# Router and expert choice one step sooner, and unused products on TensorE in its waits

## The chip, the cores and the metric

The kernel runs on one core of a Trainium2 chip. The metric is device time in microseconds from one launch. A core has TensorE (PE, matrix products and transposes into PSUM), VectorE (DVE), ScalarE (ACT), GpSimd (POOL, which also issues the indirect DMAs) and SyncE (SP, which issues the others). Each engine works through its own list in order; lists are tied together by semaphores only.

## The reference

Input x and ctx are (8, 256, 256): batch, token, feature. Two layers, each added to its input:

```
q = layernorm(x);  k = v = ctx;  8 heads of 32
ig, fg = [q,k,v] @ gate weights + bias          (per token and head)
log_D[s,t] = cumsum(log_sigmoid(fg))[s] - cumsum(...)[t] + ig[t]   for t <= s
C = (q k^T / sqrt(32)) * exp(log_D - rowmax);  h = C v / (max(|sum C|, exp(-rowmax)) + 1e-6)
x1 = x + layernorm(h) * ln_scale

xf = layernorm(x1);  logits = xf @ Wr + br;  top 2 of 8 experts, softmax of the two logits
an expert takes the first 512 tokens that chose it, in token order
out = x1 + sum over the two experts of gate * (gelu(xf @ W1[e] + b1[e]) @ W2[e] + b2[e])
```

## The kernel before, in words

All of it is written out by hand, engine by engine, in one block; the order in the text is the order on the engine. There is no planner.

**Opening and gate chain.** x and ctx come in four groups of four 128-token tiles. TensorE turns each tile (`turn`, L923 to L925), multiplies with the gate weights (`gate_product`, L934) and turns the gates back (`gate_turn`, L944). Then comes a chain of small steps that involves every engine: log sigmoid (ScalarE, VectorE), cumulative sum by two products (L976, L978), `acol` (VectorE), its transposes (L983), a running minimum as a scan (L700), its transposes (L987), the scores of unit 0, `mtok`, a product that spreads a reference row (L993), and the factors `qfac` and `kfac`. The minimum and `a` are each split into three bf16 parts, by VectorE and POOL, and SP sends these with six DMAs into `rows_l` and `rows_r`. TensorE's `log_decay(0)` waits for them (`rows_in`). Between these steps VectorE and ScalarE split the weights of expert 0 into a high and a low part (`first_low`, `first_high`).

**Attention, in steps.** A unit is half a batch, 128 tokens; there are 16 units (`UNITS`) and 21 steps. `batch_at(step, lag)` gives the batch whose turn it is at a step with a lag, and the parity of the lag says whether this is in even or in odd steps. The lags before are: 0 state product, 1 product with the state (`ps_f`), 2 heads joined and their layernorm (`earlier_keys`, `heads_joined`), 3 x1 and its statistics (`x1_of`), 4 normalised `row` on ScalarE and its four transposes on TensorE (L1074), 5 copy `rowT`, router product (L1055) and `routing` on VectorE, 6 ranks on TensorE (L1046, L1048), `slots_of` on VectorE and `scatter` on POOL (L420). In each step TensorE does `attend(step - 1)`, `scores(step)`, `log_decay(step + 1)`, `turn_back(step - 1)`, and VectorE begins with `cmat = scores * decay` (L831), for which `scores` must be done; `scores` of the next unit waits for that `cmat`, as the scores have one buffer.

**Choice of experts.** `routing(b)` adds the bias, takes the two largest logits and their indices, makes `hot` (one-hot), `sel` (their sum) and the running counts `before`; then it signals `picked`, on which TensorE's ranks and ScalarE's `gexp` wait. The rank of a token is a strictly triangular product with `sel` plus a product of ones with `before`. `slots_of(b)` makes slot numbers and the gates, signals `placed`, and POOL scatters the normalised rows, with token number and gates, into `slots` in DRAM, four indirect DMAs a batch.

**Experts.** When all scatters have landed, SP loads the rows of expert 0 in four pieces, TensorE turns them (`turn_slots`), ScalarE and VectorE make `x_hi` and `x_lo`, and TensorE does `hidden` (L1116) and `output` (L1133) for 8 experts by 8 blocks in three products each, expert after expert without a gap; VectorE adds the results, POOL gathers and scatters the output rows.

## Time and profile before

| | us |
|---|---|
| median of 3 runs (lowest, highest) | 374.29 (373.77, 374.59) |
| the profiled execution | 373.96 |
| its span, first to last instruction | 372.2 |
| TensorE busy in the span | 302.1 (81%) |
| VectorE busy | 237.4 (64%) |
| ScalarE busy | 195.6 (53%) |
| POOL busy | 202.8 (54%) |
| mean granted TensorE clock | 0.919 of 2.4 GHz |

The attention ends, and the last scatter is issued, at about 163 us; the first expert product starts at 170.66 us and the last result is added at 360.7 us. A busy share is a mean over stages with different limits, so the table alone says nothing of what a change in one stage is worth. The granted clock has two levels, 1.00 (2.4 GHz) and 0.50 (1.2 GHz); a window with a value between holds a passage from one to the other.

### The profile page before, as it was taken

What the parts mean: (1) busy time and instruction counts of PE and PEld (TensorE: products, weight loads), DVE (VectorE), ACT (ScalarE), POOL (GpSimd) and SP (SyncE); (2) the same over time, 40 slices, a digit from 0 to 9 for tenths busy, and PEclk for the clock granted to TensorE, in tenths of its full rate; (3) what the DMA queues carried; (4) which work ended last, traced back from release to release, by engine and by line L of the source; (5) the groups of instructions that cost most, each with busy time, mean ns of one, the idle gap of its engine ahead of it and who ended that gap; (6) DMA issues with size and microseconds to landing.
All of it is one profiled execution on the core that took longest, in us unless ns stands there. A gap on an engine that the chain in (4) does not pass through costs nothing.

```text
span 372.2 us, 6391 instructions
## 1 busy us (share of the span) xinstructions
PE 302.1 (81%) x2161; PEld 255.8 (69%) x2161; DVE 237.4 (64%) x633; ACT 195.6 (53%) x373; POOL 202.8 (54%) x272
## 2 busy tenths in 40 slices
PE   0696589898978762308999999999999999999970
PEld 0564357676666641306999998999989999998960
DVE  6751757999888998403665676765667656675320
ACT  1346556674676530303666665666656566665500
POOL 3460621337655574652833584855948559485670
PEclk9999569999999996555999999999999999999995
DMA  6940292002202212726535543455534542000110
GB/s 194 352 157 2 72 341 69 30 30 86 87 30 69 76 66 80 232 71 236 169 87 178 163 150 123 141 168 170 154 123 143 157 160 75 21 23 14 50 56 14
DMA packets 34248, 43.00 MB, mean 116 GB/s; under 512 B 4354, under 2 KB 27600, under 8 KB 34088
## 3 DMA queue, kind: packets, MB, share of 16 engines
q1 hardware_dynamic: 28648, 32.84, 27.9%
q0 software_dynamic: 4608, 9.53, 7.5%
q10 hardware_dynamic: 960, 0.23, 0.4%
q8 instruction: 17, 0.28, 0.3%
q14 instruction: 15, 0.12, 0.1%
HBM read 30.71 MB, written 14.81 MB: 122 GB/s over the span
## 4 chain that ended last, share of the span: by engine, by line
PE 60%; DVE 15%; issue 6%; POOL 6%; DMA 5%; ACT 3%; SPq 1%; POOLq 0%; DVEq 0%; ACTq 0%
PE ps_s L1116 25%; PE ps_a L1133 11%; PE ps_f L1133 5%; PE ps_o L1133 5%; DMA x_all<-in_x_dram 3%; POOL slots L420 3%; DVE cmat L831 3%; PE ps_x L1095 2%; PE ps_a L1147 2%; DVE x_all L811 1%; PE ps_f L944 1%; PE ps_o L1020 1%; PE ps_s L956 1%; DVE stat L795 1%; ACT row L574 1%
## 5 line engine op out<-in xcount | busy, mean ns | idle before, releaser
L888 DVE TENSOR_TENSOR w_lo<-w_raw,w_hi 128x512 fp32r<-128x512 f32 x56 | 44.7, 798 | 57.3 <-ACT w_hi L622 57.2
L616 ACT ACTIVATE g_f<-ps_s,b_cols 128x512 f32<-128x512 f32 x64 | 44.1, 688 | 63.5 <-PE ps_s L1116 63.2
L895 DVE TENSOR_TENSOR g_lo<-g_f,g_hi 128x512 fp32r<-128x512 f32 x64 | 50.8, 794 | 5.1 <-ACT g_hi L626 5.1
L1116 PE MATMUL ps_s<-x_hi,w_hi 128*128 128x512 f32 x128 | 52.1, 407 | 0.7 <-DVE x_lo L852 0.7
L481 POOL DMA_INDIRECT out_dram<-res,token x32 | 33.7, 1052 | 33.2 <-DVE res L879 26.4
L1116 PE MATMUL ps_s<-x_hi,w_lo 128*128 128x512 f32 x128 | 51.3, 401 | 0.0
L1116 PE MATMUL ps_s<-x_lo,w_hi 128*128 128x512 f32 x128 | 51.3, 400 | 0.0
L471 POOL DMA_INDIRECT acc<-out_dram,token x32 | 34.0, 1063 | 27.3 <-DMA out_dram<-res,token 19.0
L420 POOL DMA_INDIRECT slots<-row,slot_i x32 | 32.5, 1017 | 29.8 <-DVE row L738 22.9
L626 ACT ACTIVATE g_hi<-g_f 128x512 fp32r<-128x512 f32 x64 | 39.8, 622 | 0.3
L622 ACT ACTIVATE w_hi<-w_raw 128x512 fp32r<-128x512 f32 x56 | 34.8, 622 | 0.0
L476 POOL TENSOR_TENSOR acc<-acc,bias_w 128x256 f32<-128x256 f32 x32 | 33.0, 1058 | 0.2
L1133 PE MATMUL ps_a<-w_lo,g_hi 128*128 128x256 f32 x112 | 31.7, 283 | 0.0
L1133 PE MATMUL ps_a<-w_hi,g_hi 128*128 128x256 f32 x112 | 31.6, 282 | 0.0
L1133 PE MATMUL ps_a<-w_hi,g_lo 128*128 128x256 f32 x112 | 31.6, 282 | 0.0
L461 POOL TENSOR_SCALAR bias_w<-b_b,gate_w 128x256 f32<-128x256 f32 x32 | 22.5, 716 | 14.5 <-DMA b_b<-in_L_ffn_b_dram 9.3
L1116 PEld LDWEIGHTS ps_s<-x_lo,w_hi 128*128 128x128 f32 x128 | 24.6, 192 | 5.8
L1116 PEld LDWEIGHTS ps_s<-x_hi,w_hi 128*128 128x128 f32 x128 | 24.8, 194 | 4.3 <-issue 1.1
L1116 PEld LDWEIGHTS ps_s<-x_hi,w_lo 128*128 128x128 f32 x128 | 24.7, 193 | 3.4
L831 DVE TENSOR_TENSOR cmat<-ps_s,decay 128x1024 f32<-128x1024 f32 x16 | 19.6, 1224 | 7.2 <-PE ps_s L956 6.2
L1133 PEld LDWEIGHTS ps_a<-w_hi,g_hi 128*128 128x128 f32 x112 | 21.1, 188 | 2.7
L1133 PEld LDWEIGHTS ps_a<-w_lo,g_hi 128*128 128x128 f32 x112 | 21.1, 188 | 2.1
(214 smaller groups left out, 741.0 us busy)
## 6 DMA issues: line engine op xcount, KB each, us to landing
w_raw<-in_L_ffn_W_dram SPq DMA_DIRECT2D x64, 256.0 KB, 2.9
slots<-pad_row SPq DMA_DIRECT2D x1, 4160.0 KB, 15.6
xg<-slots SPq DMA_DIRECT2D x7, 520.0 KB, 3.9
x_all<-in_x_dram SPq DMA_DIRECT2D x4, 512.0 KB, 9.4
c_all<-in_ctx_dram SPq DMA_DIRECT2D x4, 512.0 KB, 9.9
out_dram<-x_all SPq DMA_DIRECT2D x8, 256.0 KB, 2.2
b_b<-in_L_ffn_b_dram SPq DMA_DIRECT2D x1, 1024.0 KB, 6.4
xg<-slots SPq DMA_DIRECT2D x4, 130.0 KB, 2.2
```

The source lines that it names most:

```text
L420: nc.gpsimd.indirect_dma_start(slots, bass.IndirectOffsetOnAxis(ap=slot_i[:, b % 2, c:c + 1], axis=0), row[:, b % ROWS, i, :], None, bound ...
L471: nc.gpsimd.indirect_dma_start(acc[:, t, :], None, out_rows, bass.IndirectOffsetOnAxis(ap=token[:, e % 3, t:t + 1], axis=0), bounds_check= ...
L476: nc.gpsimd.tensor_tensor(acc[:, t, :], acc[:, t, :], bias_w[:, t, :], ALU.add).then_inc(acc_ready, 1)
L481: nc.gpsimd.indirect_dma_start(out_rows, bass.IndirectOffsetOnAxis(ap=token[:, e % 3, t:t + 1], axis=0), res[:, t, :], None, bounds_check= ...
L616: nc.scalar.activation(g_f[:, g % 3, :], ps_s[:, (g % 2) * CAP:(g % 2 + 1) * CAP], ACT.Gelu, bias=b1_cols[:, g:g + 1]).then_inc(gelu_done, 1)
L622: nc.scalar.activation(w_hi[(e + 1) % 2][:, j, :], w_raw[:, j, :], ACT.Copy).then_inc(w_hi_ready, 1)
L626: nc.scalar.activation(g_hi[:, g % HJ, :], g_f[:, g % 3, :], ACT.Copy).then_inc(g_hi_ready, 1)
L831: nc.vector.tensor_tensor(cmat[:, u % 2, :], ps_s[:, :], decay[:, u % 2, :], ALU.mult).then_inc(c_ready, 1)
L888: nc.vector.tensor_tensor(w_lo[(e + 1) % 2][:, j, :], w_raw[:, j, :], w_hi[(e + 1) % 2][:, j, :].bitcast(F32), ALU.subtract).then_inc(w_lo ...
L895: nc.vector.tensor_tensor(g_lo[:, g % HJ, :], g_f[:, g % 3, :], g_hi[:, g % HJ, :].bitcast(F32), ALU.subtract).then_inc(g_lo_ready, 1)
L1116: last = mm(bank, a, b[:, s, k, :], start=(n == 0), stop=(n == 3 * KC - 1))
L1133: last = mm(out_bank(t), a[:, g % HJ, cols], b, start=(j == 0 and n == 0), stop=(j == HJ - 1 and n == 2))
```

## The change

Four edits. (1) Router and choice go from lag 5 to lag 4, ranks, slots and scatters from lag 6 to lag 5; there are 20 steps instead of 21. So `routing` is now in the even steps, behind `heads_joined`, and `slots_of` in the odd ones, behind `x1_of`. On TensorE the transposes of `row` stand ahead of the state product and the router product behind it, in the same step; on ScalarE the copy `rowT` stands behind `decay_exp`. (2) POOL issues all four scatters of a batch together in the odd step, except for batch 5, whose second half comes a step later. (3) `picked` is signalled after `sel`, a new semaphore `counted` after the sums; the rank of the second half takes its first half's counts by one product more. (4) `keep_clock(n, bank)` issues n products of 128 rows by 512 columns in bf16 whose result nobody reads; it is called in the gate chain and in `log_decay(0)` (6, 3, 6, 5, 4), in the steps from 16 on (4, 4, 2, 8 and 14 or 4), and, 34 of them, after the last `placed`.

```diff
--- before.py
+++ after.py
@@ -231,7 +231,7 @@
         row_turned, rowT_ready = sem("row_turned"), sem("rowT_ready")
-        ranked = sem("ranked")
+        ranked, counted = sem("ranked"), sem("counted")
         router_done, picked, gexp_ready, placed = sem("router_done"), sem("picked"), sem("gexp_ready"), sem("placed")
@@ -247,7 +247,7 @@
         UNITS = NT
-        STEPS = UNITS + 5
+        STEPS = UNITS + 4
         NSMALL = 8
@@ -436,16 +436,14 @@
                     last.then_inc(x1_rstd, 1)
-                if step == UNITS + 1:
-                    scatter(5, [1])
-                if (b := batch_at(step, 6)) is not None:
-                    scatter(b, [0])
+                if (b := batch_at(step, 5)) is not None:
+                    scatter(b, [0] if step == UNITS - 1 else range(2))
                 if (b := batch_at(step, 2)) is not None:
...
                     nc.gpsimd.tensor_tensor(rs_h[:, :], rs_h[:, :], eps_half[:, 0:2], ALU.pow).then_inc(h_rstd, 1)
-                if (b := batch_at(step, 6)) is not None and b != 5:
-                    scatter(b, [1])
+                if step == UNITS:
+                    scatter(5, [1])
@@ -556,11 +554,6 @@
             for step in range(STEPS):
-                if (b := batch_at(step, 5)) is not None:
-                    act.wait_ge(row_turned, b + 1)
-                    if b >= 1:
-                        act.wait_ge(router_done, b)
-                    nc.scalar.activation(rowT[:, :, :], ps_r.rearrange("p (k s) -> p k s", k=KC), ACT.Copy).then_inc(rowT_ready, 1)
                 if 0 <= step - 1 < UNITS:
@@ -576,10 +569,15 @@
                     diag_queries(step + 1)
-                if (b := batch_at(step, 6)) is not None and b <= 5:
+                if (b := batch_at(step, 5)) is not None and b <= 5:
                     pair_exp(b)
...
                     decay_exp(step + 1)
+                if (b := batch_at(step, 4)) is not None:
+                    act.wait_ge(row_turned, b + 1)
+                    if b >= 1:
+                        act.wait_ge(router_done, b)
+                    nc.scalar.activation(rowT[:, :, :], ps_r.rearrange("p (k s) -> p k s", k=KC), ACT.Copy).then_inc(rowT_ready, 1)
                 if (b := batch_at(step, 0)) is not None:
@@ -595,7 +593,7 @@
                                          ).then_inc(o_taken[0], 1)
-                if (b := batch_at(step, 5)) is not None and b >= 6:
+                if (b := batch_at(step, 4)) is not None and b >= 6:
                     pair_exp(b)
@@ -757,10 +755,11 @@
                     dve.wait_ge(ranked, b)
-                link(nc.vector.tensor_tensor(sel[:, :, :], hot[:, b % 2, :, 0, :], hot[:, b % 2, :, 1, :], ALU.add))
+                nc.vector.tensor_tensor(sel[:, :, :], hot[:, b % 2, :, 0, :], hot[:, b % 2, :, 1, :], ALU.add).then_inc(picked, 1)
+                dve.wait_ge(picked, b + 1)
                 link(nc.vector.tensor_tensor(before[:, 2 * b + 1, :], before[:, 2 * b, :], sel[:, 0, :], ALU.add))
                 nc.vector.tensor_tensor(before[:, 2 * b + 2, :], before[:, 2 * b + 1, :], sel[:, 1, :], ALU.add
-                                        ).then_inc(picked, 1)
+                                        ).then_inc(counted, 1)
@@ -831,13 +830,13 @@
                     earlier_keys(b)
-                if (b := batch_at(step, 6)) is not None:
-                    slots_of(b)
                 if (b := batch_at(step, 2)) is not None:
...
                 if (b := batch_at(step, 5)) is not None:
+                    slots_of(b)
+                if (b := batch_at(step, 4)) is not None:
                     routing(b)
@@ -906,6 +905,11 @@
+            def keep_clock(n, bank):
+                for _ in range(n):
+                    mm(bank, identb[:, :], mask[:, :], start=True, stop=True, skip_group_check=True)
             def turn_weights():
@@ -971,17 +975,20 @@
             gate_turn(NG - 1)
+            pe.wait_ge(consts, 2)
+            keep_clock(6, ps_s[:, 0:512])
             pe.wait_ge(logf_ready, 1)
-            pe.wait_ge(consts, 2)
             mm(ps_t[:, 0:NT * NH], tri[:, :], logf[:, :, :].rearrange("p t h -> p (t h)"), start=True, stop=False,
...
                skip_group_check=True).then_inc(csum_done, 1)
+            keep_clock(3, ps_s[:, 0:512])
             pe.wait_ge(acol_ready, 1)
...
             last.then_inc(a_turned, 1)
+            keep_clock(6, ps_s[:, 0:512])
             pe.wait_ge(m_scanned, 1)
@@ -989,6 +996,7 @@
+            keep_clock(5, ps_a[:, 512:1024])
             pe.wait_ge(mtok_ready, 1)
@@ -997,6 +1005,7 @@
                     pe.wait_ge(exps_in, 1)
+                    keep_clock(4, ps_a[:, 0:512])
                     pe.wait_ge(rows_in, 96)
@@ -1038,23 +1047,36 @@
                     log_decay(step + 1)
+                if step == UNITS:
+                    keep_clock(4, ps_s[:, 0:512])
                 if 0 <= step - 1 < UNITS:
                     turn_back(step - 1)
-                if (b := batch_at(step, 6)) is not None:
+                if step == UNITS:
+                    keep_clock(4, ps_s[:, 0:512])
+                if (b := batch_at(step, 4)) is not None:
+                    pe.wait_ge(row_ready, b + 1)
+                    if b >= 1:
+                        pe.wait_ge(hot_ranked, b)
+                    for k in range(KC):
+                        for i in range(2):
+                            last = nc.tensor.transpose(ps_r[:, (2 * k + i) * P:(2 * k + i + 1) * P],
+                                                       row[:, b % ROWS, i, k * P:(k + 1) * P], ident[:, :])
+                    last.then_inc(row_turned, 1)
+                    if step >= UNITS:
+                        keep_clock(2, ps_s[:, 0:512])
+                if (b := batch_at(step, 5)) is not None:
                     pe.wait_ge(picked, b + 1)
+                    if b >= 1:
+                        pe.wait_ge(counted, b)
                     for i in range(2):
-                        mm(ps_r[:, 64 + i * E:64 + (i + 1) * E], stri[:, :], sel[:, i, :], start=True, stop=False,
-                           skip_group_check=True)
-                        last = mm(ps_r[:, 64 + i * E:64 + (i + 1) * E], ones_b[:, :], before[:, 2 * b + i, :], start=False,
-                                  stop=True, skip_group_check=True)
+                        at = ps_r[:, 64 + i * E:64 + (i + 1) * E]
+                        mm(at, stri[:, :], sel[:, i, :], start=True, stop=False, skip_group_check=True)
+                        if i == 1:
+                            mm(at, ones_b[:, :], sel[:, 0, :], start=False, stop=False, skip_group_check=True)
+                        last = mm(at, ones_b[:, :], before[:, 2 * b, :], start=False, stop=True, skip_group_check=True)
                     last.then_inc(ranked, 1)
-                if (b := batch_at(step, 5)) is not None:
-                    pe.wait_ge(rowT_ready, b + 1)
-                    for i in range(2):
-                        for k in range(KC):
-                            last = mm(ps_r[:, i * E:(i + 1) * E], rowT[:, k, i * P:(i + 1) * P], wr_sb[:, k, :],
-                                      start=(k == 0), stop=(k == KC - 1), skip_group_check=True)
-                    last.then_inc(router_done, 1)
+                    if step >= UNITS:
+                        keep_clock(8, ps_s[:, 0:512])
                 if (b := batch_at(step, 0)) is not None:
@@ -1066,14 +1088,14 @@
                 if (b := batch_at(step, 4)) is not None:
-                    pe.wait_ge(row_ready, b + 1)
-                    if b >= 1:
-                        pe.wait_ge(hot_ranked, b)
-                    for k in range(KC):
-                        for i in range(2):
-                            last = nc.tensor.transpose(ps_r[:, (2 * k + i) * P:(2 * k + i + 1) * P],
-                                                       row[:, b % ROWS, i, k * P:(k + 1) * P], ident[:, :])
-                    last.then_inc(row_turned, 1)
+                    pe.wait_ge(rowT_ready, b + 1)
+                    for i in range(2):
+                        for k in range(KC):
+                            last = mm(ps_r[:, i * E:(i + 1) * E], rowT[:, k, i * P:(i + 1) * P], wr_sb[:, k, :],
+                                      start=(k == 0), stop=(k == KC - 1), skip_group_check=True)
+                    last.then_inc(router_done, 1)
+                    if step >= UNITS:
+                        keep_clock(14 if b == NBATCH - 2 else 4, ps_s[:, 0:512])
                 if (b := batch_at(step, 1)) is not None:
@@ -1148,6 +1170,8 @@
+            pe.wait_ge(placed, NBATCH)
+            keep_clock(34, ps_s[:, 0:512])
             turn_slots(0)
```

## Rows read from the trace of the kernel before

**Rows 1.** windows (from:to, length, busy time of each engine, granted clock, DMA share, GB/s)

```profile
35.00:36.00 1.00, 0.00 (x0) 0.00 (x0) 0.58 (x2) 0.32 (x2) 0.00 (x0) 0.91 0.00 0
140.00:142.00 2.00, 1.31 (x10) 1.07 (x9) 1.72 (x10) 0.60 (x1) 0.59 (x1) 0.91 0.00 0
```

**Rows 2.** timeline of TensorE (start, length, instruction, count, [idle before <- releaser])

```profile
36.68 0.80 PE L976 MATMUL ps_x<-logf,tri 128*128 128x128 f32 x2 [1.85 <-DVE logf L689]
```

**Rows 3.** chain of waits, gate chain to step 2 (start, length, what)

```profile
38.40 0.65 PE ps_o L983 x2
43.51 2.36 DMA rows_r<-part_m
46.01 1.01 PE ps_a L1006 x8
47.02 0.98 PE ps_a L1009 x2
51.10 0.88 PE ps_f L1065 x4
51.98 1.48 PE ps_o L1020 x16
54.52 0.55 PE ps_a L1006 x8
55.07 0.54 PE ps_a L1009 x2
56.50 1.02 PE ps_o L1020 x16
```

**Rows 4.** timeline of VectorE, the first cmat

```profile
49.15 1.23 DVE L831 TENSOR_TENSOR cmat<-ps_s,decay 128x1024 f32<-128x1024 f32 x1 [0.74 <-ACT decay L555]
```

**Rows 5.** table of waits, 84 to 134 us (who <- whom: total, times, longest)

```profile
DVE gdiff L734 <- ACT gexp L549: 1.0, 3, 0.4
```

**Rows 6.** timeline of VectorE, cmat of two even steps

```profile
114.98 1.23 DVE L831 TENSOR_TENSOR cmat<-ps_s,decay 128x1024 f32<-128x1024 f32 x1
126.96 1.22 DVE L831 TENSOR_TENSOR cmat<-ps_s,decay 128x1024 f32<-128x1024 f32 x1
```

**Rows 7.** timeline of TensorE in the loop, full clock

```profile
117.21 0.60 PE L1074 MATMUL ps_x<-ident,row 128*128 128x128 f32 x4
121.26 0.96 PE L1055 MATMUL ps_x<-wr_sb,rowT 128*128 128x8 f32 x8
```

**Rows 8.** timeline of ScalarE in the loop

```profile
127.03 1.09 ACT L574 ACTIVATE row<-x_all,nb,rs 128x256 f32<-128x256 f32 x2 [1.85 <-POOL nb L437]
128.92 1.00 ACT L555 ACTIVATE decay<-ps_a 128x1024 f32<-128x1024 f32 x1
```

**Rows 9.** timelines of VectorE, POOL and TensorE, the last batches

```profile
145.14 0.89 DVE L811 SCALAR_TENSOR_TENSOR x_all<-h_sb,rs_h,x_all 128x256 f32<-128x256 f32 x2 [0.68 <-POOL rs_h L446]
147.20 0.23 POOL L434 TENSOR_SCALAR rs<-mv 128x2 f32<-128x2 f32 x1 [2.16 <-DVE mv L821]
150.15 1.12 PE L1074 MATMUL ps_x<-ident,row 128*128 128x128 f32 x4 [0.95 <-ACT row L574]
151.95 1.88 PE L1055 MATMUL ps_x<-wr_sb,rowT 128*128 128x8 f32 x8 [0.69 <-ACT rowT L563]
155.18 0.17 DVE L760 TENSOR_TENSOR sel<-hot 128x16 bf16<-128x16 f32 x1
155.81 0.19 PE L1046 MATMUL ps_x<-sel,stri 128*128 128x8 bf16 x1 [1.98 <-DVE before L762]
157.45 0.17 DVE L738 COPY row<-token_id 128x2 uint32<-128x2 uint32 x1
```

**Rows 10.** timeline of TensorE, first expert

```profile
170.66 0.77 PE L1116 MATMUL ps_s<-x_hi,w_hi 128*128 128x512 f32 x1 [0.72 <-DVE x_lo L852]
175.85 0.39 PE L1116 MATMUL ps_s<-x_hi,w_hi 128*128 128x512 f32 x1
177.23 0.28 PE L1133 MATMUL ps_a<-w_hi,g_hi 128*128 128x256 f32 x1
```

## The prediction, as put on record before the run

> **What bounds the kernel now.** I read the views in this order: the windows with TensorE's granted clock, the chain of waits, the timelines of the engines around the two stretches with a low clock, and the table of waits for the loop between them.
>
> The clock first [rows 1, 2]. TensorE runs at 2.4 GHz almost everywhere, but it is at 1.2 GHz in two stretches. It falls between 35 and 36 us, after TensorE's last gate product ended at 36.68 - 1.85 = 34.8 us, and is back before 54.5 us, where a unit's `log_decay` takes 0.55 instead of 1.01 [rows 3]. It falls again between 140 and 142 us (what TensorE did there was ranking, four transposes and the start of the router product), and comes back only inside the first expert: there the first twelve 128x512 products take 175.85 - 170.66 = 5.19 us, 0.43 each, and the next six 1.38 us, 0.23 each [rows 10].
>
> In the first stretch the chain [rows 3] goes through the gate chain, a DMA that brings the parts of the running minimum (lands at 45.87), then TensorE work at the low clock: `log_decay` of unit 0 (1.01 + 0.98), the exponential, `log_decay` of unit 1 (the same again, not shown), the state product (0.88) and `attend(0)` (1.48). From about 60 us to 141 us VectorE is the bound: from one even step's `cmat` to the next takes 126.96 - 114.98 = 11.98 us [rows 6], and VectorE is idle in it only where `slots_of` waits for ScalarE's `gexp`, 1.0 us in three pairs together [rows 5]. In the tail (141 to 171 us) nothing overlaps: it is one path through all engines [rows 9], then four scatters, the landing, the reload and the first expert. From 170.66 us to 360 us TensorE is the bound at full clock, so whatever is won or lost before 170.66 us reaches the end whole.
>
> **The change part by part.**
>
> *Products in the gate chain* (6 + 3 + 6 + 5 + 4). What one costs: two 128x512 bf16 products with the same operands are 0.54 us of the chain at full clock [rows 3], 0.27 each; the nearest back-to-back rows, the expert products of 512 columns, are 0.23 at 2.4 GHz and 0.43 at 1.2 GHz [rows 10]. I take 0.23. They lie in waits of TensorE: six fill 34.8 to 36.2 (the next real product starts after 36.6), three end before `acol` at 38.35, six after the turn of `acol` end at 40.1 where the scan's result comes about 39.9, five end at 42.7 before `mtok` at 43.5, four end at 45.4 before the DMA at 45.6. So at full clock none holds anything up by over 0.2 us, and TensorE never rests more than about one microsecond, except 42.7 to 43.5 and around the DMA. I expect the clock to stay at 2.4 GHz. Then, against the rows:
> - the two transposes of `acol`, 0.65 at the low clock, 0.35 at full: the DMA is issued and lands 0.3 sooner;
> - `log_decay(0)`: 1.99 becomes 0.55 + 0.54 = 1.09, the rows of a unit at full clock [rows 3]: 0.9;
> - `log_decay(1)`: again 0.9;
> - the state product 0.88 to about 0.5 (the same ratio): 0.4;
> - `attend(0)` 1.48 to 1.02: 0.5.
>
> Together 3.0 us at the `cmat` of unit 1. What could be late instead: VectorE's `cmat(0)`. It starts now at 49.15 after 0.74 us idle [rows 4], so VectorE is free at 48.4, and its `first_low` before that starts sooner by the 0.6 us that the turn of `acol` and the reference product save: it could start at 47.9, and `attend(0)` is only needed at 49.3. The 3.0 us hold. From there on the loop is inside the chip's engines and moves as a whole. Ends: 3.2, and if the clock falls all the same at the DMA wait, 0.5.
>
> *Router and choice one step sooner, in the loop.* Nothing is removed: VectorE has the same work per pair of steps, `routing` in the even and `slots_of` in the odd step. `gexp` is now ready before `slots_of` asks (ranks are read a step after the choice): at most 1.0 us goes [rows 5]. What it adds is a tighter ring. In the even step TensorE now waits for `row`, ahead of the state product, and then for `rowT`, ahead of `attend` of the next step; behind it stand `attend` and `scores`, and VectorE's next `cmat` waits for them. The ring: VectorE's statistics of x1 to the start of the transposes 2.95 (147.20 to 150.15 [rows 9]), transposes 0.60 [rows 7] hidden under ScalarE's `q_diag` (0.80, from the end of `row` at 128.12 to 128.92) and `decay` (1.0) [rows 8], `rowT` 0.7 [rows 9], router product 0.96 [rows 7], `attend` and `scores` 2.1, `cmat` and x1 with its statistics 1.2 + 1.9: 11.6 with handing over, against 11.98 - 0.24 = 11.7 of VectorE's own work. So VectorE stays the bound by a hair. Pairs at the beginning, where VectorE isn't full, may lose some 0.3. Scatters: POOL now issues all four of a batch together after `slots_of`, about 5 us, and the next `rs_h` comes behind them; x1 needs it 3 to 4 us after `h_stats`, some 1.3 us later than POOL has it. Net I take 0.5 us won; ends 1.0 won, 2.0 lost (0.3 a pair over six pairs).
>
> *The last batch.* Before, VectorE went from `heads_joined(7)` to x1 of batch 7 with 0.68 us idle [rows 9]; now `routing(6)` (1.75 us) stands between. It fills the idle time and costs 1.1 us. In return `routing(7)` comes straight behind it. At full clock the transposes take 0.60 for 1.12 and the router product 0.96 for 1.88 [rows 7, 9]: 1.5 us won. Ranks wait only for `sel`, not for the two sums behind it: `sel` ends at 155.36, ranking started at 155.81 [rows 9], 0.4 won. Together 1.9. `ones_b` x `sel` adds one product of eight columns, under 0.05. The products laid in here must not be in the way: 14 after the router product of batch 6 run about 3.3 us, to about 147 us, and ranking of batch 6 is wanted by VectorE only after x1 of batch 7 at about 148; eight after that end 1 us before `row(7)`; two and four lie under ScalarE's copy and VectorE's choice. If the clock falls once in this stretch (there are some 2 us without work before `row(7)`), 1.0 of the 1.5 us is lost.
>
> *34 products after the last `placed`.* Now it is 170.66 - 157.6 = 13.0 us from the last `placed` to the first expert product [rows 9, 10]. 34 x 0.23 = 7.8 us lie inside it and end before the reloaded rows are there. But then come about 5 us in which TensorE has only the eight transposes. The clock fell soon after 34.8 us, and during transposes and router products at 140 us [rows 1, 2]. So I expect it low again when the first expert starts in most runs. At stake: 6.57 us for 18 products now, 18 x 0.23 = 4.2 at full clock, 2.4 us [rows 10]. I take 0.6, nearer to nothing; ends 0 and 2.4. One transpose stands behind the last landing: 0.1.
> The Trainium skill ("TensorE: Matmul & The Clock Gate", section "Wait - 56ns, not 53.3ns?") has 512 columns at 215.7 ns start to start when warm. That would be an estimated 7.3 us for the 34 instead of 7.8, a longer rest before the first expert, and speaks for the lower end of this term; with 0.27 as in the chain they'd take 9.2 us and it would speak for the upper.
>
> **The sum**: 3.0 + 0.5 - 1.1 + 1.9 + 0.1 + 0.6 = 5.0 us. The profiled execution took 373.96 us (its span 372.2), so it would take 369.0; the median of the runs shown is 374.29, 0.33 above it, so the forecast for a median is **369.3 us**.
>
> **Rivals.**
> - *A, the first expert starts at full clock.* For it: 7.8 us of dense work shortly before. Against: some 5 us with transposes only. Then 1.8 us more: 367.5.
> - *B, the clock falls in the gate chain.* For it: from 42.7 to 46 us TensorE has only the reference product, the four and the DMA to wait for. Then the 3.0 shrink to 0.5: 371.8.
> - *C, slower: the ring becomes the bound.* My ring has 11.6 us against VectorE's 11.7. For it: TensorE and ScalarE are in order, and a late `row` now holds `attend` and `scores` as well. Against: every term is from a row. From 0.8 us a pair over VectorE's work (six pairs and more) it eats the gain; with 1.0 us a pair it costs 6 us: 375.3.
> - *D, the change doesn't do what it says*: products don't keep the clock up. Then each costs 0.43. In the gate chain the six before the turn of the minimum end 1.4 us late, the reference product some 2 us late and the four before `log_decay(0)` add to 2.7 us; in the tail the 14 and the eight run 9.5 us and hold `row(7)`'s transposes 3 us. With the 1.1 for `routing(6)`: about 380.
>
> **How the numbers follow.** My forecast 52% (own range 368.0 to 370.8), A 20%, B 13%, C 9%, D 6%. 0.2% (0.75 us) is about what a measurement of this kernel can tell from no change. A, B and my own case are faster; C is slower or the same. Faster 85%, same 5%, slower 10%. The range for 8 in 10: from A with the gexp waits gone (366.3) to B with a part of the ring's loss (372.6).
>
> **What would show it.** The clock at 1.00 in every slice from 35 to 141 us (else B); `attend(0)` at about 49 us and the first paired `cmat` 3 us sooner; the even-to-even distance of `cmat` at 11.7 (C: 12 or more, VectorE idle before `cmat` or before `logits`); no VectorE wait for `gexp`; VectorE without a gap between `heads_joined(7)` and x1; transposes and router product of batch 7 at 0.6 and 0.96; 13 us less 0.1 from `placed` to the first expert product, and the pitch of that expert's first products, 0.43 or 0.23, which separates A. The forecast is wrong if the low clock returns before 60 us, or if a pair of steps gets longer than now.

## The result: slower, and where the time went

| | before | changed |
|---|---|---|
| median (lowest, highest), us | 374.44 (373.77, 374.78), 4 runs | 380.29 (376.19, 384.48), 4 runs |
| ratio, 95% interval | | 1.0126 (1.0075 to 1.0177) |
| profiled execution, us | 373.96 | 376.19 |
| start of the first expert product, us | 170.66 | 172.37 |
| TensorE busy | 302.1 (81%) | 326.6 (87%) |

The forecast was 369.3 us. The changed kernel is slower, and its four runs spread over 8 us where the four of before lie within 1 us. The ratio and its interval leave out one slow run of the changed kernel, 384.48 us, so they lie below the ratio of the two medians, 1.0156. The profiled execution is the quickest of the four (mean granted clock 0.948, the other three 0.930 to 0.934), so the trace shows the mildest form of the loss.

The page of the changed kernel, slices of the span (each of the 40 slices is 9.4 us; PEclk is the granted clock in tenths):

```profile
PE   0688798889877988797999999999999999999970
PEclk9999999897999889786999999999999999999995
```

The low clock of the gate chain [rows 1] is gone, but slices that were full before are not: the clock now falls inside the attention loop. Windows of the changed kernel (columns as in [rows 1]), four in the loop (it is also low from 154.5 to 161.5 us and from 171.5 to 179 us):

```profile
70.00:72.00 2.00, 2.00 (x16) 1.50 (x14) 1.10 (x9) 0.93 (x3) 0.21 (x1) 0.50 0.00 0
84.00:86.00 2.00, 2.00 (x14) 1.26 (x11) 1.54 (x6) 0.99 (x4) 1.18 (x2) 0.50 0.19 67
121.00:123.00 2.00, 2.00 (x19) 1.67 (x18) 1.83 (x13) 0.01 (x1) 1.84 (x3) 0.50 0.37 133
135.00:137.00 2.00, 2.00 (x12) 1.18 (x8) 1.26 (x10) 0.80 (x2) 0.95 (x2) 0.50 0.11 38
```

Timeline of TensorE in the changed kernel, one even step of the loop (start, length, instruction, count, idle before and what ended it):

```profile
117.61 0.66 PE L1062 MATMUL ps_x<-ident,row 128*128 128x128 f32 x4 [1.06 <-ACT row L567]
118.11 0.62 PE L1087 MATMUL ps_f<-v_aug,kdec 128*128 128x132 f32 x4
119.80 1.24 PE L1094 MATMUL ps_x<-wr_sb,rowT 128*128 128x8 f32 x8 [1.08 <-ACT rowT L580]
120.96 1.98 PE L1029 MATMUL ps_o<-cmat,v_aug 128*64 128x128 f32 x16
122.87 1.65 PE L960 MATMUL ps_s<-q_diag,xcT 64*128 64x256 f32 x8
```

TensorE rests twice, 1.06 us for `row` and 1.08 us for `rowT`; between and behind the rests stand four transposes, the state product and the router product of eight columns. Then the clock is down, and `attend` (`ps_o<-cmat,v_aug`) and `scores` (`ps_s<-q_diag,xcT`) take 1.98 and 1.65 us. At full clock they are 1.09 and 1.13, as at 47.33 and 48.35:

```profile
47.33 1.09 PE L1029 MATMUL ps_o<-cmat,v_aug 128*64 128x128 f32 x16
48.35 1.13 PE L960 MATMUL ps_s<-q_diag,xcT 64*128 64x256 f32 x8
```

The rests alone don't tell which even step loses the clock. In the same view, the transposes of `row` and the router product of two others:

```profile
105.39 0.66 PE L1062 MATMUL ps_x<-ident,row 128*128 128x128 f32 x4 [1.05 <-ACT row L567]
107.57 1.06 PE L1094 MATMUL ps_x<-wr_sb,rowT 128*128 128x8 f32 x8 [1.08 <-ACT rowT L580]
130.59 0.66 PE L1062 MATMUL ps_x<-ident,row 128*128 128x128 f32 x4 [0.27 <-ACT row L567]
132.77 1.06 PE L1094 MATMUL ps_x<-wr_sb,rowT 128*128 128x8 f32 x8 [1.08 <-ACT rowT L580]
```

The step at 105 us has both rests and keeps the clock; the one at 131 us has 0.27 and 1.08 and loses it. Of the six even steps from 4 to 14 the clock falls in four. All four have the 1.08 us ahead of `rowT`; ahead of `row` they have 1.01, 0.27, 1.06 and 0.27.

`attend` and `scores` stand ahead of VectorE's next `cmat`, which comes late. Timeline of VectorE in the changed kernel, its `cmat` in the loop:

```profile
63.51 1.23 DVE L830 TENSOR_TENSOR cmat<-ps_s,decay 128x1024 f32<-128x1024 f32 x1 [0.40 <-PE ps_s L960]
77.39 1.22 DVE L830 TENSOR_TENSOR cmat<-ps_s,decay 128x1024 f32<-128x1024 f32 x1
91.78 1.23 DVE L830 TENSOR_TENSOR cmat<-ps_s,decay 128x1024 f32<-128x1024 f32 x1 [1.79 <-PE ps_s L960]
103.75 1.22 DVE L830 TENSOR_TENSOR cmat<-ps_s,decay 128x1024 f32<-128x1024 f32 x1
115.97 1.22 DVE L830 TENSOR_TENSOR cmat<-ps_s,decay 128x1024 f32<-128x1024 f32 x1
128.94 1.22 DVE L830 TENSOR_TENSOR cmat<-ps_s,decay 128x1024 f32<-128x1024 f32 x1
```

From even step to even step it takes 13.88 us (63.51 to 77.39) and 14.39 (77.39 to 91.78) where the clock falls, 12.22 (103.75 to 115.97) where it doesn't, and 12.97 (115.97 to 128.94) where it falls again. The table of waits for 60 to 140 us says the same for VectorE, first the kernel before, then the changed one with TensorE's two new waits (us in all, times, longest):

```profile
DVE cmat L831 <- PE ps_s L956: 0.4, 1, 0.4
```

```profile
DVE cmat L830 <- PE ps_s L960: 6.5, 6, 1.8
PE ps_x L1094 <- ACT rowT L580: 5.7, 6, 1.1
PE ps_x L1062 <- ACT row L567: 3.7, 5, 1.1
```

The account of the two profiled executions, each term a distance between the same two instructions, changed less before:

| stretch | before | changed | |
|---|---|---|---|
| up to the first turn of `acol` | 38.40 | 36.29 | -2.1 |
| from there to `cmat(1)` | 16.17 | 13.24 | -2.9 |
| `cmat(1)` to statistics of x1, batch 7 | 92.29 | 100.27 | +8.0 |
| statistics to the last `placed` | 10.76 | 9.65 | -1.1 |
| last `placed` to the first expert product | 13.04 | 12.92 | -0.1 |
| the first 18 expert products | 6.57 | 7.09 | +0.5 |

Together +2.23, and the whole execution is 2.23 longer. The first line isn't the change's doing: the code up to the last gate product is the same, but TensorE works at full speed from 15.8 us on in this execution and from 22.5 us on in that of before (last section). The gate chain pays what was forecast. The loop eats it nearly three times over.

### The profile page after: what moved, and what is told of

Read it like the earlier page. It is cut to its first block, busy times and chain, and to the rows that moved or that the text cites. A ratio compares the mean times of both kernels' runs of the same rounds, so it can differ in the third digit from the quotient of the medians.

```text
span 374.5 us, 6619 instructions
## 1 busy us (share of the span) xinstructions
PE 326.6 (87%) x2273; PEld 265.4 (71%) x2273; DVE 235.5 (63%) x633; ACT 196.0 (52%) x373; POOL 202.9 (54%) x272
## 4 chain that ended last, share of the span: by engine, by line
PE 64%; DVE 12%; issue 6%; ACT 5%; DMA 5%; POOL 4%; SPq 1%; DVEq 0%; ACTq 0%; POOLq 0%
PE ps_s L1138 25%; PE ps_a L1155 11%; PE ps_f L1155 5%; PE ps_o L1155 5%; PE ps_s L960 3%; DMA x_all<-in_x_dram 3%; PE ps_o L1029 3%; DVE cmat L830 2%; PE ps_x L1094 2%; PE ps_x L1117 2%; PE ps_a L1169 2%; DVE x_all L810 1%; POOL rs L435 1%; ACT row L567 1%; PE ps_f L948 1%
## 5 line engine op out<-in xcount | busy, mean ns | idle before, releaser
L894 DVE TENSOR_TENSOR g_lo<-g_f,g_hi 128x512 fp32r<-128x512 f32 x64 | 49.4, 772 | 5.1 <-ACT g_hi L624 5.1
L469 POOL DMA_INDIRECT acc<-out_dram,token x32 | 36.5, 1141 | 29.0 <-DMA out_dram<-res,token 20.8
L420 POOL DMA_INDIRECT slots<-row,slot_i x32 | 33.3, 1041 | 13.4 <-issue 10.3
L474 POOL TENSOR_TENSOR acc<-acc,bias_w 128x256 f32<-128x256 f32 x32 | 29.1, 939 | 0.2
L911 PE MATMUL ps_s<-mask,identb 128*128 128x512 bf16 x95 | 24.9, 412 | 0.0
```

The source lines that it names most:

```text
L420: nc.gpsimd.indirect_dma_start(slots, bass.IndirectOffsetOnAxis(ap=slot_i[:, b % 2, c:c + 1], axis=0), row[:, b % ROWS, i, :], None, bound ...
L469: nc.gpsimd.indirect_dma_start(acc[:, t, :], None, out_rows, bass.IndirectOffsetOnAxis(ap=token[:, e % 3, t:t + 1], axis=0), bounds_check= ...
L474: nc.gpsimd.tensor_tensor(acc[:, t, :], acc[:, t, :], bias_w[:, t, :], ALU.add).then_inc(acc_ready, 1)
L894: nc.vector.tensor_tensor(g_lo[:, g % HJ, :], g_f[:, g % 3, :], g_hi[:, g % HJ, :].bitcast(F32), ALU.subtract).then_inc(g_lo_ready, 1)
```

## Experiments

Medians beside a kernel before of 374.1 to 374.5 us on the same chip; ratios are to it, with their intervals. Nothing of the computation is left out in any kernel.

### Each part of the change alone

**Gate products alone** in the kernel before. The same calls as in the change (6, 3, 6, 5, 4), no other edit:

```diff
+            keep_clock(5, ps_a[:, 512:1024])
             pe.wait_ge(mtok_ready, 1)
...
                     pe.wait_ge(exps_in, 1)
+                    keep_clock(4, ps_a[:, 0:512])
                     pe.wait_ge(rows_in, 96)
```

> The kernel before with the 24 products of the gate chain and of log_decay(0) only; order and tail as before. Theory C (the low clock inside the loop costs the gain, through the new order): the gate chain's 3 us come and stay, about 371.3, and no slice between 60 and 140 us is below full clock. Theory P (the products themselves hold work up or upset the clock later): no gain, 374 or more.

Measured: 373.93 us (371.6 to 376.93), ratio 0.9997 (0.9966 to 1.0028): no gain. Windows of this kernel, 46 to 50 us, and below them the timeline of its TensorE:

```profile
46.00:48.00 2.00, 1.58 (x10) 0.52 (x10) 0.92 (x2) 1.28 (x3) 2.00 (x4) 0.59 1.05 352
48.00:50.00 2.00, 1.30 (x9) 0.90 (x10) 1.25 (x2) 0.64 (x1) 0.32 (x1) 0.50 1.06 346
```

```profile
43.88 0.43 PE L1002 MATMUL ps_a<-mtok,last_row 128*128 128x64 f32 x2 [1.18 <-DVE floor_n L712]
44.76 1.04 PE L912 MATMUL ps_a<-mask,identb 128*128 128x512 bf16 x4 [0.45 <-DVE kfac L715]
48.70 1.03 PE L1016 MATMUL ps_a<-rows_r,rows_l 6*128 6x128 bf16 x8 [1.12 <-ACT decay L555]
```

The clock survives to 46 us and then falls, behind rests of 1.18 and 0.45 us, just before what it was held for. In the changed kernel's profiled execution nearly the same rests (1.17 and 0.45) did not bring it down. So this part is rival B, and with these counts it is a matter of the execution: of the seven kernels here that have them, the traces of four show the fall at 45 to 46 us, three don't.

I had also expected no slice below full clock from 60 to 140 us. That missed: in the loop of this kernel, which has the old order, the clock falls too, behind a rest of 1.35 us at 104 us, and again at 135 us. One of its windows:

```profile
106.00:108.00 2.00, 2.00 (x20) 1.67 (x18) 1.78 (x8) 1.70 (x6) 1.03 (x1) 0.55 0.00 0
```

It costs nothing there: from even step to even step `cmat` takes 11.99 us (102.87 to 114.86), before 12.11 (102.87 to 114.98), and from `cmat(1)` to the statistics of batch 7 it is 92.32 us for 92.29. So a low clock in the loop is not a loss by itself; in the new order it is one because VectorE comes to wait for `scores`.

**Denser gate products** in the kernel before: eight ahead of `mtok`, eight right behind the reference product, ahead of the wait for `exps_in`, in place of 5 and 4.

```diff
+            keep_clock(8, ps_a[:, 512:1024])
             pe.wait_ge(mtok_ready, 1)
             mm(ps_a[:, 512:512 + BH], last_row[:, :], mtok[:, 0, :], start=True, stop=True).then_inc(ref_ready, 1)
+            keep_clock(8, ps_a[:, 0:512])
```

> The kernel before with products in the gate chain only, as in the first run of that kind, but eight instead of five ahead of the wait for mtok and eight right behind the reference product instead of four ahead of the wait for the DMA. Theory G (with the fewer products the clock still fell in some executions just before log_decay(0), because TensorE rests there): now it stays at full clock through 46 us, attend(0) comes some 3 us sooner than before, and the time is 371 to 372 with a smaller spread than 371.6 to 376.9. Rival (products in the gate chain bring nothing whatever the clock does): 374, as the first one's median.

Measured: 371.34 us (369.96 to 372.24), ratio 0.9919 (0.9897 to 0.9942). The later of these windows and, below it, the same places of TensorE in this kernel:

```profile
48.00:50.00 2.00, 1.63 (x16) 1.26 (x18) 1.58 (x2) 0.75 (x2) 0.45 (x1) 1.00 1.06 347
```

```profile
44.01 0.43 PE L1002 MATMUL ps_a<-mtok,last_row 128*128 128x64 f32 x2 [0.53 <-DVE floor_n L712]
48.37 0.62 PE L1016 MATMUL ps_a<-rows_r,rows_l 6*128 6x128 bf16 x8 [1.12 <-ACT decay L555]
```

The reference product stands at 44.01 for 43.88 with five, so eight hold nothing up that counts; the clock stays, here and in the five other kernels with the denser products, and `log_decay(1)` takes 0.62 for 1.03. The gate term is real, some 3 us; to hold in every trace here it needs more products than the change has.

**The order alone**: the changed kernel with every `keep_clock` call taken out.

> The new order alone: router and choice one step sooner, no product without a use anywhere. Theory C: the clock falls in the loop as in the changed kernel (TensorE waits for row and rowT in every even step), and nothing is won in the gate chain: slowest of all, 380 to 384. Theory R (the ring of waits is longer than VectorE's work even at full clock): 380 too, but with even-to-even distances of cmat of 12.3 us or more in pairs whose clock stays up. Theory P: 373 or less, because the order is not what costs.

Measured: 382.21 us (379.87 to 385.51), ratio 1.0225 (1.015 to 1.0301). VectorE waits 7.5 us for `scores` before `cmat` between 60 and 140 us (before 0.4), and the clock falls at about 77, 114 and 128 us. The new order brings the loss in the loop by itself; the products at the gate chain and in the tail are not needed for it.

**The products alone**: the old order, gate products as in the change, products in the steps from 16 on at the matching places, 34 after the last `placed`.

> The order of before with products in the gate chain, in the steps from 16 on and 34 after the last placed. Theory C: 3.0 from the gate chain, about 1.0 to 1.5 from the router chains of the last two batches at full clock, nothing at the first expert: 369.5 to 370.5. Theory P: the tail's products cost as much as they bring, 371 to 374.

Measured: 371.63 us (367.72 to 374.24), ratio 0.9873 (0.9802 to 0.9945), somewhat above the 369.5 to 370.5 expected. With the order alone at some +8 and this at -3 to -5 (median, ratio), the two halves make about what the whole shows. The products are not free here: the clock falls at 133 us, the eight laid in at step 16 run partly at the low clock, and VectorE waits for the ranks of batch 6 behind them. Timeline of VectorE in this kernel:

```profile
137.66 0.19 DVE L720 TENSOR_TENSOR hotrank<-hot,ps_x 128x32 f32<-128x32 f32 x1 [1.15 <-PE ps_x L1062]
```

### Is it the low clock, or the longer ring?

If the clock makes the loss, products in TensorE's two new rests must take it away, though they add work to the engine that is late. If the ring is too long in itself (rival C), they must make it worse.

**Both rests filled** in the changed kernel:

```diff
+                if step < UNITS and batch_at(step, 4) is not None:
+                    keep_clock(5, ps_o[:, :])
                 if (b := batch_at(step, 4)) is not None:
                     pe.wait_ge(row_ready, b + 1)
...
                     last.then_inc(state_done, 1)
+                if step < UNITS and batch_at(step, 4) is not None:
+                    keep_clock(5, ps_o[:, :])
                 if (b := batch_at(step, 4)) is not None:
                     pe.wait_ge(rowT_ready, b + 1)
```

> The changed kernel with ten products more in every even step before 16: five ahead of the wait for row, five ahead of the wait for rowT, into the attention output's bank, which is free there. Theory C: the clock stays up through the loop and the distances of cmat fall to 11.7 to 12.1: 369 to 371. Theory R: the clock stays up and the distances stay at 12.5 or more: 375 and above.

Measured: 371.66 us (369.51 to 375.12), ratio 0.9937 (0.9902 to 0.9972): 8.6 us less than the changed kernel by the medians, some 7 by the two ratios. Windows of this kernel, and below them an even step of its TensorE:

```profile
121.00:123.00 2.00, 2.00 (x14) 1.14 (x12) 1.75 (x7) 1.98 (x5) 1.41 (x2) 1.00 0.30 106
135.00:137.00 2.00, 2.00 (x26) 1.79 (x28) 1.83 (x11) 0.62 (x3) 1.62 (x3) 1.00 0.09 32
```

```profile
119.43 1.24 PE L911 MATMUL ps_o<-mask,identb 128*128 128x512 bf16 x5
120.65 0.66 PE L1064 MATMUL ps_x<-ident,row 128*128 128x128 f32 x4
...
121.59 1.24 PE L911 MATMUL ps_o<-mask,identb 128*128 128x512 bf16 x5
122.84 1.06 PE L1098 MATMUL ps_x<-wr_sb,rowT 128*128 128x8 f32 x8
```

The windows that stood at 0.50 stand at 1.00 (these two and those of 70 and 84 us), no rest is left on TensorE in the step, and the distances from even to even step are 12.1 to 12.2 us from 70 to 119 us, and 11.77 in the last pair, of which more below. The low clock is the cause of the loss in the loop; the ring at full clock isn't.

Not all of the 8.6 us is the loop. Between the two profiled executions the stretch from `cmat(1)` to the statistics of batch 7 is 5.9 us shorter (94.36 for 100.27), and the first expert's 18 products are 2.8 shorter (4.27 for 7.09), because there the clock happens to be up; the gate chain is 4.1 longer, because there it fell.

**Each rest alone.** Five products ahead of the wait for `row` only, and five ahead of the wait for `rowT` only:

> The changed kernel with five products ahead of the wait for row only, in even steps before 16; the rest ahead of rowT (1.08 us) stays. Theory C, both rests count together: a part of the loss comes back, fewer slices with a low clock between 60 and 140 us than in the changed kernel: 372 to 376. Rival (only the rest ahead of rowT matters): 379 to 381, as the changed kernel.

> The changed kernel with five products ahead of the wait for rowT only, in even steps before 16; the rest ahead of row stays. Filling only the first rest gave 374.6, filling both 371.7, the changed kernel has 380.3, moving rowT forward gave 373.1. Theory C (each rest counts about alike): 373 to 375. Rival (the rest ahead of rowT is what counts and the one ahead of row hardly): 371 to 372.

Measured: ahead of `row` 374.55 us (372.28 to 379.04), ratio 0.9989 (0.9954 to 1.0024), and the clock still falls at 97 to 101 us, behind a rest of 1.07 us for `rowT`, but in one step only; ahead of `rowT` 370.69 us (369.43 to 372.38), ratio 0.9917 (0.9888 to 0.9947), below both ranges expected, clock full from 60 to 140 us, though TensorE still rests for up to 1.06 us ahead of `row` in the steps before 16. So the rest ahead of `rowT`, the last one before `attend` and `scores`, is the one that counts most. Why a step with the same rests loses the clock in one place and keeps it in another stays open.

**The rest made shorter by order**: on ScalarE the copy `rowT` goes ahead of `decay_exp`, so TensorE's wait for it nearly goes; no product added.

```diff
                     diag_queries(step + 1)
+                if (b := batch_at(step, 4)) is not None:
+                    act.wait_ge(row_turned, b + 1)
...
-                if (b := batch_at(step, 4)) is not None:
```

> The changed kernel with the copy rowT moved ahead of decay_exp on ScalarE, so TensorE's wait for rowT of 1.08 us in each even step is nearly gone; no product added. Theory C with the ring: even-to-even distances fall from 12.2 to 11.7 or 11.8 us where the clock is up, and the clock falls less often between 60 and 140 us, because one of the two rests is gone: 370 to 376. Rival (the clock falls because of the first rest, ahead of row, alone, or by chance of phase): distances fall to 11.8 but the clock falls as often, 378 to 381.

Measured: 373.11 us (370.28 to 376.29), ratio 0.999 (0.9954 to 1.0027): 7.2 us less than the changed kernel by the medians, some 5 by the ratios. TensorE's wait for `rowT` is 0.23 us, there is no low clock in the loop, and VectorE's wait for `scores` is 0.4 us as before. The trace is of the quickest of the ten runs (mean granted clock 0.964, in the two slowest 0.938); what the clock did in the loop of the others is not shown. This takes the low clock away without adding any work to TensorE: a third way to the same end. But the distances stay at 12.2 and don't come to the 11.7 that I expected, so `rowT` was not what made them long.

### Why 12.2 and not 11.7

In a pair at full clock VectorE is never idle, and yet the pair is 0.5 us longer than the 11.7 us of VectorE's work. Timeline of the changed kernel around 110.8 us, VectorE and POOL:

```profile
110.83 0.60 POOL L408 TENSOR_TENSOR kdec<-c_all,kfac 128x256 f32<-128x256 f32 x1
110.84 0.61 DVE L760 TENSOR_TENSOR before<-before,sel 128x8 bf16<-128x8 bf16 x1
```

The small add of the counts, 0.16 us else, takes 0.61, as long as the `kdec` product that POOL runs beside it. The change moved `routing` to where `kdec` runs; the last pair, in which POOL makes no `kdec`, has 11.77. The Trainium skill ("SBUF — State Buffer", section "SBUF: two separate sides") says that a GpSimd operation and a VectorE operation with two SBUF inputs take a shared pair of ports by an exclusive lock, the other one waiting for the whole instruction; by that rule the add would be held until `kdec` is done, and the trace agrees: it ends at 111.45 us, `kdec` at 111.43. The test moves `decayed_keys` behind the statistics of x1 on POOL, in a kernel with the loop, gate chain and expert start already held (**all held**, below):

```diff
             for step in range(STEPS):
-                if (b := batch_at(step, -3)) is not None and b >= 2:
-                    decayed_keys(b)
...
                     last.then_inc(x1_rstd, 1)
+                if (b := batch_at(step, -3)) is not None and b >= 2:
+                    decayed_keys(b)
```

> The held new order (the run labelled new_held) with POOL's decayed_keys moved from the head of the odd step to behind the x1 rstd of the same step, ahead of the four scatters. Theory K: in the new order kdec (0.61 us on POOL, two SBUF inputs) begins while VectorE is at the add for the counts, which then takes 0.61 instead of 0.16; moved, cmat distances fall from 12.22 to 11.78 in the four pairs that have a kdec, 1.8 us less than new_held: 367.8. Rival: the collision only moves to slots_of, whose adds and products have two SBUF inputs as well; distances stay at 12.2: 369.6.

Measured: distances 11.77 and 11.78 in every full pair, and 369.31 us (368.17 to 370.93), ratio 0.9886 (0.9849 to 0.9923). Tile view of `before` (ns, lowest, median, highest), first the changed kernel, then this one:

```profile
L760 DVE TENSOR_TENSOR before<-before,sel x8: 161/162/610, 70.9 to 157.6; 128x8 bf16<-128x8 bf16 x8
```

```profile
L760 DVE TENSOR_TENSOR before<-before,sel x8: 161/162/165, 72.0 to 151.5; 128x8 bf16<-128x8 bf16 x8
```

In the trace the collision is shown and removed; from `cmat(1)` to the statistics of batch 7 it is worth 1.35 us (94.02 to 92.67). I had expected 1.8 us of the whole; in the medians it is 0.3 us (369.62 to 369.31), less than they can tell.

### The start of the first expert, and what the order is worth

**All held**: the changed kernel with `rowT` ahead of `decay_exp`, five products ahead of the wait for `row`, the dense gate products, 40 after the last `placed`, two ahead of each further piece of `xg`, four ahead of the first expert product.

> The new order with rowT ahead of decay_exp, five products ahead of the wait for row in even steps before 16, the stronger gate chain products of the run before last, 40 instead of 34 after the last placed, two ahead of each further piece of expert 0's rows and four ahead of its first product. If clock and ring are the whole of it: cmat distances of 11.7 to 11.8, clock up from 16 us to the end, the first expert's 18 products in 4.2 us instead of 6.6 to 7.3: 364 to 367.

Measured: 369.62 us (367.57 to 372.87), ratio 0.9896 (0.9864 to 0.9928). I had expected 364 to 367: the pairs still take 12.2 us, and the clock still falls, from 141 to 144 us. **The same without any product after the last `placed`**:

> new_held without any product after the last placed (neither the 40, nor those between the pieces of expert 0's rows, nor the four ahead of its first product). If these keep the clock up for the first expert: its 18 products take 6.6 to 7.3 us instead of 4.26, and the time is 2.4 us more, 372. Rival (work before makes no difference there): 369.6.

Measured: 372.92 us (371.87 to 374.21), ratio 0.9974 (0.9951 to 0.9998). The products at the start of the experts are worth 3.3 us in the medians, 2.9 by the ratios. Timeline of TensorE, first without them, then with them:

```profile
169.14 0.77 PE L1140 MATMUL ps_s<-x_hi,w_hi 128*128 128x512 f32 x1 [0.72 <-DVE x_lo L851]
175.87 0.28 PE L1157 MATMUL ps_a<-w_hi,g_hi 128*128 128x256 f32 x1
```

```profile
166.50 0.47 PE L1142 MATMUL ps_s<-x_hi,w_hi 128*128 128x512 f32 x1 [0.27 <-DVE x_lo L851]
170.76 0.38 PE L1159 MATMUL ps_a<-w_hi,g_hi 128*128 128x256 f32 x1
```

The 18 products take 6.73 us (169.14 to 175.87) against 4.26 (166.50 to 170.76): 2.5 us, the upper end that the prediction gave this term.

The 34 products of the change alone can do it too. Of the six kernels that have these and no others there, the traces of three show the 18 products at 4.27 us (both rests filled, `rowT` filled, `rowT` moved), three at 5.81 to 7.09 (old order, `row` filled, the change; in the first of these the clock falls within them). What separates them is not shown.

**The same products in the old order** (router at lag 5, ranks at lag 6):

> The order of before with the same products in gate chain, tail and ahead of the first expert. Gate chain 3.0, tail 1.0 to 1.5, first expert 2.4 against before: 367 to 368. If it is as fast as the new order held up by products, the new order is worth nothing by itself; I expect the new order 1.5 to 3 us faster (a step less in the last batches, no wait for gexp).

Measured: 369.29 us (366.1 to 371.18), ratio 0.9875 (0.983 to 0.992), against 369.62 with the new order, where I had expected the new order to be 1.5 to 3 us faster. Once the clock is held, the new order is worth nothing that can be measured. The traces tell why (us):

| stretch | old order | new order | keys moved |
|---|---|---|---|
| `cmat(1)` to statistics of x1, batch 7 | 92.22 | 94.02 | 92.67 |
| statistics to the last `placed` | 11.27 | 9.13 | 9.82 |
| last `placed` to the first expert product | 13.06 | 12.60 | 13.53 |
| the first 18 expert products | 4.27 | 4.26 | 4.26 |

What the new order wins behind the statistics it has lost ahead of them, most of it by the collision with `kdec`. Each column is one execution, and the low clock in the last batches (3 to 10 us long in all three) differs from one to the next.

**The best version**: the one with `decayed_keys` moved, and 16 products instead of 8 behind the ranks of batch 6, where TensorE rested 2.26 us for `row(7)`.

```diff
-                        keep_clock(8, ps_s[:, 0:512])
+                        keep_clock(16 if b == NBATCH - 2 else 8, ps_s[:, 0:512])
```

> The held new order with decayed_keys moved (the run labelled keys) and sixteen instead of eight products behind the ranks of batch 6, where TensorE still rests 2.3 us ahead of the row of batch 7. If the low clock of 147.5 to 155 us in that run comes from this rest: it is gone in the profile, transposes and router product of batch 7 take 0.60 and 0.96, and the time is 1.0 to 1.5 less: 368. Rival (the sixteen delay the transposes of batch 7, or the clock falls elsewhere in the tail): 369.3 or more.

Measured: 368.22 us (367.45 to 369.93), ratio 0.9854 (0.9827 to 0.9881): some 6 us faster than the kernel before, and 12 than the change (medians). Its windows for gate chain, loop and tail:

```profile
35.00:60.00 25.00, 21.51 (x173) 13.44 (x176) 16.64 (x33) 15.77 (x37) 8.89 (x16) 1.00 0.57 179
60.00:140.00 80.00, 72.24 (x678) 53.68 (x688) 74.09 (x282) 48.32 (x108) 43.90 (x69) 1.00 0.16 56
140.00:171.00 31.00, 28.76 (x150) 15.52 (x152) 11.83 (x66) 7.41 (x14) 14.41 (x19) 1.00 0.59 183
```

The clock is at 1.00 in all three, which the changed kernel has in the first only (0.89 in the others). TensorE is busy for 89% of the span, against 81% in the kernel before, and the kernel is faster: the busy share says nothing of whether the work is of use.

## Why the prediction was wrong, step by step

- **The step that failed: router and choice one step sooner, in the loop** (forecast 0.5 us won, ends 1.0 won and 2.0 lost; in the profiled execution 6.9 us lost besides the 1.1 forecast for `routing(6)`, which is 7.4 from the forecast). I built the ring of `row`, transposes, `rowT`, router product, `attend`, `scores` from rows at full clock and found 11.6 us beside 11.7, and so "VectorE stays the bound by a hair". I asked about the clock only where I knew it to be low. The two new waits of TensorE, which I named, are rests of up to 1.06 and 1.08 us in an even step, and behind them the clock fell in four of six. With `attend` and `scores` at 1.98 and 1.65 us for 1.09 and 1.13, 1.4 us are added to a ring that had 0.1 us of room. A ring that close has to be worked out at both levels of the clock. [rows 1] had the warning: the clock fell at 140 us while TensorE did just such work, and the prediction used it for the first expert only. The 7.4 is 92.29 - 0.5 + 1.1 = 92.9 forecast from `cmat(1)` to the statistics of batch 7, against 100.27. With the clock held it is 94.0 to 94.4 (`rowT` moved, both rests filled), so the clock makes some 6 us of it; with `decayed_keys` moved as well it is 92.64 (52.03 to 144.67 in the best version), so the collision makes the other 1.4. But for these two the sum was right to 0.3 us.
- **"The clock at 1.00 in every slice from 35 to 141"**: wrong, and so is "if a pair of steps gets longer than now", the prediction's own sign of being wrong: up to 14.39 us for 11.98. I had tied the clock to the gate chain.
- **The Trainium skill** ("TensorE: Matmul & The Clock Gate", section "A second HAM failure mode: psum-queue depth-cycling") describes a kernel of 512-column bf16 products in which "the PE micro-idles between MM groups frequently enough that HAM oscillates" (HAM is its name for what sets the granted clock). By that rule, the trace agrees in the main: four falls in the loop, each behind a rest of 1.08 us, and none in the trace with that rest filled; the step at 105 us, with the same rests and no fall, it doesn't account for. It would have been a rival of this case, and I had not made it one.
- **Rival C** had the place right (a late `row` holds `attend` and `scores`) and neither the mechanism nor the price: 1.0 us a pair and 375.3 us in all. Measured, against the same pairs before, 3.5, 2.6 and 1.0 us in three pairs and next to nothing in the others, and 380.3. It assumed the ring at full clock; that ring, held, is no bound (the two fillings and the move of `rowT`).
- **Ring at full clock, 11.7**: 12.22. VectorE is the bound, as I said, but its own work grew by the collision with `kdec`, 0.5 us a pair, which I had not looked for: I moved `routing` on VectorE without laying POOL's list beside it. The `gexp` waits did go, as forecast.
- **Gate products, 3.0 us**: mechanism and size right where the clock holds: from the turn of `acol` to `cmat(1)` 2.9 us less in the profiled execution of the change and 2.7 to 2.8 with the denser products. Where it fell at 45 to 46 us, three traces have 0.3 to 0.4 left; the fourth, low from 34 to 38 us as well, is 1.2 slower than before. I gave "the clock falls" 13%; with 5 and 4 products it fell in four traces of seven, so rival B was given far too small a chance, and only luck kept it out of the trace of the change.
- **Last batch, -1.1 and +1.9**: VectorE goes from `heads_joined(7)` to `routing(6)` to x1 without a gap, as forecast. From the statistics to `placed` 1.1 us are won, not 1.9: the transposes took 0.66 but the router product 1.59, at a clock that had fallen behind the 2.26 us rest before `row(7)`. That was in the text as "if the clock falls once in this stretch".
- **First expert, 0.6 and 0.1**: by the timeline of TensorE in the changed kernel,

```profile
172.37 0.77 PE L1138 MATMUL ps_s<-x_hi,w_hi 128*128 128x512 f32 x1 [1.14 <-DVE x_lo L851]
...
179.46 0.28 PE L1155 MATMUL ps_a<-w_hi,g_hi 128*128 128x256 f32 x1
```

it does start at the low clock, as forecast, and comes back from it later than before (172.37 to 179.46, 18 products in 7.09 us for 6.57). The 0.6 was -0.5 here. But "low in most runs" is not borne out: of six traces with the 34 products three have all 18 at full clock, so rival A had 20% where about half would have been right. The 34 also end later than I said: the clock was low when they began, and with the eight ahead of them they run from 157.77 to 168.66 us, right up to the first transpose, so that 3.7 us and not 5 are left. `placed` to the first product is 0.12 us shorter, as forecast.
- **One unused product, 0.23**: 14 of them from 145.69 to the next instruction at 148.71, 0.216 each. The Trainium skill has 215.7 ns ("TensorE: Matmul & The Clock Gate", section "Wait - 56ns, not 53.3ns?"), and the trace agrees. It hardly changes the sum.

## What to carry to other kernels

Where a change adds a wait to TensorE, ask what the granted clock does behind it, even far from the stretches where it is low now: work out the loop once at 1.2 GHz, and if it doesn't hold at that, the change needs cover for the new rests. Products of unused result cost nothing that shows in a rest that is long enough for them at the clock it then has, and they help to hold the clock; here those in the last rest before the work that has to be quick did most, five in one place for 9.6 us in the medians (7.8 by the ratios). A low clock by itself is not a loss: look whether the engine that bounds the stretch comes to wait. When work moves on VectorE, lay POOL's list beside it at the new place.

## What was not expected of the hardware

- The clock is a matter of the single execution where rests are near what it bears. Before, the runs lay within 1.0 us (four of them) to 4.5 us (23 of them); the change's four lie within 8.3, those of the order alone (four) within 5.6, of the best version (six, clock at 1.00 from 35 us to the experts) within 2.5. A profile of such a kernel is one draw, and its verdict needs the times.
- The same holds ahead of all that changed. Timeline of TensorE in the opening, the changed kernel, then the kernel before, the same two transposes and the next two:

```profile
16.12 0.38 PE L929 MATMUL ps_s<-ident,xn 128*128 128x128 f32 x2
16.34 0.38 PE L927 MATMUL ps_s<-ident,c_all 128*128 128x128 f32 x2
```

```profile
16.51 0.64 PE L925 MATMUL ps_s<-ident,xn 128*128 128x128 f32 x2
16.94 0.64 PE L923 MATMUL ps_s<-ident,c_all 128*128 128x128 f32 x2
```

  0.22 us from one pair to the next, and 0.43: one at full and one at half speed, and 2.1 us of the whole. The granted clock stands at 1.00 in both traces from the start of the record, also at 10 to 14 us, where the pairs follow at 0.43 in both; so ahead of its first recorded fall this column can't be taken at its word, and the pitch of equal products is what to read. What decides when the chip comes to full speed stays open. So does what brought the clock down at 46 us in one trace and not in another, and in one even step and not in the next, with nearly the same rests.
- An add of 128x8 on VectorE, with both inputs in SBUF, can take 0.61 us for 0.16 beside a 128x256 elementwise product on POOL.
